# Second attention: the layer norm of x moves from VectorE to ScalarE, with a bias column from the Newton block

**Profile.** One profiled execution on the slowest core, in us unless ns is written; L12 is line 12 of the kernel. 1 busy time (PEld: TensorE's weight loads), 2 busy tenths in 40 slices (PEclk: granted clock), 3 DMA queues, 4 the chain that ended last, 5 costly groups with the idle time before them and its releaser, 6 DMA issues.

```text
span 1033.3 us, 23035 instructions
## 1 busy us (share of the span) xinstructions
PE 885.5 (86%) x7015; PEld 614.4 (59%) x7016; DVE 787.8 (76%) x1667; ACT 503.1 (49%) x1401; POOL 444.1 (43%) x408
## 2 busy tenths in 40 slices
PE   2999999998685799999999367898899999757776
PEld 1677777776462366666666235666566676535555
DVE  4799999998658466555444457999999888789996
ACT  3777777776235344444444243343334333155553
POOL 2212212121000643222231488899897444556664
PEclk9999999999795799999999778899999999969998
DMA  3000000052100111111111111000000000000000
GB/s 130 12 12 8 10 8 10 8 205 89 56 27 1 31 43 41 41 43 43 41 41 33 51 42 37 19 24 23 21 20 10 8 8 1 1 1 18 20 20 23
DMA packets 36514, 33.04 MB, mean 32 GB/s; under 512 B 6557, under 2 KB 33181, under 8 KB 36213
## 3 DMA queue, kind: packets, MB, share of 16 engines
q1 hardware_dynamic: 32117, 23.57, 7.1%
q0 software_dynamic: 4352, 8.92, 3.2%
HBM read 23.56 MB, written 8.91 MB: 31 GB/s over the span
## 4 chain that ended last, share of the span: by engine, by line
PE 61%; DVE 25%; issue 6%; POOL 4%; ACT 3%; DMA 1%; DVEq 1%; ACTq 0%; POOLq 0%
PE ps_tr L906 12%; PE ps_out L921 6%; PE ps_tr L781 6%; PE ps_nat L792 4%; DVE ps_nat L1430 4%; DVE down L1419 4%; PE ps_tr L1067 3%; PE ps_nat L914 3%; PE ps_out L802 3%; PE ps_tr L785 3%; PE ps_tr L975 3%; PE ps_tr L991 2%; PE ps_nat L1016 2%; PE ps_out L1007 2%; DVE head_sum L1424 2%
## 5 line engine op out<-in xcount | busy, mean ns | idle before, releaser
L570 ACT ACTIVATE probs<-ps_tr,neg_max 128x128 f32<-128x128 f32 x512 | 139.3, 387 | 57.3 <-DVE neg_max L1159 43.2
L455 POOL DMA_INDIRECT xg<-tok_z,slot_tok x72 | 70.4, 977 | 211.7 <-PE ps_in L897 134.4
L906 PE MATMUL ps_tr<-gate_up,xgT 128*128 x288 | 137.6, 601 | 2.1 <-ACT xgT L622 2.1
L427 POOL TENSOR_TENSOR slotted<-kT,slot_mask 128x512 f32<-128x512 f32 x32 | 33.3, 1042 | 194.3 <-ACT kT L557 194.3
L494 POOL TENSOR_TENSOR gate_up<-gate_up,head_sum 128x1280 f32<-128x1280 f32 x32 | 92.4, 2888 | 56.4 <-DVE gate_up L1445 56.4
L685 ACT ACTIVATE gate_up<-ps_tr 128x1024 f32<-128x1024 f32 x64 | 62.2, 1021 | 83.9 <-PE ps_tr L991 83.7
L1335 DVE COPY y_tile<-ps_out 128x128 f32<-128x128 f32 x72 | 21.0, 291 | 102.1 <-PE ps_out L921 102.1
L1159 DVE TENSOR_REDUCE neg_max<-ps_tr 128x4 f32<-128x512 f32 x128 | 82.1, 682 | 18.3 <-PE ps_tr L785 18.1
L622 ACT ACTIVATE xgT<-ps_in,beta,gamma 128x128 f32<-128x128 f32 x72 | 32.9, 457 | 126.8 <-PE ps_in L897 126.8
L1430 DVE TENSOR_REDUCE ps_nat<-ps_tr 128x64 f32<-128x1024 f32 x64 | 75.6, 1225 | 21.5 <-PE ps_tr L975 21.3
L1165 DVE COPY probs<-ps_nat 128x512 f32<-128x512 f32 x128 | 82.2, 683 | 4.6 <-PE ps_out L802 3.4
(11 more groups left out here) (219 smaller groups left out, 1988.8 us busy)
## 6 DMA issues: line engine op xcount, KB each, us to landing
sorted_y<-y_tile SPq DMA_DIRECT2D x72, 64.0 KB, 1.5
ctxT<-ctxT_dram SPq DMA_DIRECT2D x64, 64.0 KB, 1.8
gate_up<-gate_up_dram SPq DMA_DIRECT2D x1, 4096.0 KB
x_res<-x_dram SPq DMA_DIRECT2D x4, 512.0 KB, 5.7
down<-down_dram SPq DMA_DIRECT2D x1, 2048.0 KB
tok_z<-zn SPq DMA_DIRECT2D x8, 256.0 KB, 2.7
out_dram<-down SPq DMA_DIRECT2D x32, 64.0 KB, 1.6
xg<-tok_z,slot_tok POOLq DMA_INDIRECT x72, 2.4
```

The costliest lines, as they stand in the source:

```text
L570: ins = act.activation(probs_nat[:, s, j, :], ps_tr[:, s, j * P:(j + 1) * P], ACT.Exp, bias=neg_max[:, u % 2, 4 * s + j:4 * s + j + 1])
L906: pe.matmul(ps_tr[:, 2 * (u % 2) + half, :], xgT[:, u, :], gate_up[:, bass.ds(e, 1), half * F:(half + 1) * F].rearrange("p a f -> p (a f)" ...
```

**Timings so far.**

| what | value |
|---|---|
| median of 3 runs | 1040.03 us |
| the profiled execution's own time | 1035.07 us |
| its span | 1033.3 us |
| PE busy | 885.5 us (86%) |
| DVE busy | 787.8 us (76%) |
| ACT busy | 503.1 us (49%) |
| POOL busy | 444.1 us (43%) |
| share of the chain that ended last | PE 61%, DVE 25%, issue 6%, POOL 4%, ACT 3% |

**Computes.**

```python
def _layernorm(x, axis=-1, eps=1e-05):
    m = jnp.mean(x, axis=axis, keepdims=True)
    v = jnp.var(x, axis=axis, keepdims=True)
    return (x - m) / jnp.sqrt(v + eps)

# _L1_xattn_ref, 16 heads of 8
    q = jnp.einsum('bsd,ed->bse', qi, Wq)...   # k, v likewise from ctx_1024
    scores = jnp.einsum('bhqd,bhkd->bhqk', q, k) / math.sqrt(DK)
    attn = jax.nn.softmax(scores, axis=1)      # over the heads, not the keys
    x = jnp.einsum('bhqk,bhkd->bhqd', attn, v)
    out = jnp.einsum('bsd,ed->bse', x.transpose(0, 2, 1, 3).reshape(b, sq, H * DK), Wo)

    x = x + _L0_xattn_ref(_layernorm(x), ctx_1024, ctx_1024, mask, ...)
    x = x + _L0_ffn_ref(_layernorm(x), ...)    # 8 experts, 2 for each token, and a shared one
    x = x + _L1_xattn_ref(_layernorm(x), ctx_1024, ctx_1024, ...)
    x = x + _L1_ffn_ref(_layernorm(x), ...)    # quantised feed-forward
```

**Patch.** VectorE's layer norm of a batch becomes an activation of ScalarE, x * rstd + bias, and the bias -mean * rstd is a column of `once` that the Newton block writes in one more operation (k == NEWTON_SEM - 1). The Newton block of a later group waits, ahead of its seed, until ScalarE has used the rstd of the group before. On ScalarE the norm of batches 0 and 1 stands ahead of the steps; in a step it stands behind the projection copies, ahead of the weighing for i < 8, and behind the weighing for later i, where the weighing opens the step. ScalarE's steps of this stage are no longer a loop on the engine but written out, so the order is by step number also for the last weighings.

```diff
--- before.py
+++ after.py
@@ -29,7 +29,7 @@
 LEAD = RING + 1
 BY_VECTOR = 48
 NEWTON = 3
-NEWTON_SEM = 7 + 3 * NEWTON
+NEWTON_SEM = 8 + 3 * NEWTON
 LN_EPS = 1e-5
 MASKED = -1e30
 RSQRT_SEED = 1597463007.0
@@ -63,6 +63,13 @@
 def gather_batches(i):
     first = {0: [5, 6, 7], 1: [8, 9], 2: [10, 11], 3: [12, 13], 4: [14, 15], 5: [16, 17]}
     return first[i] if i in first else [b for b in [i + 12] if b < B]
+
+
+GROUP_END = {FIRST - 1: (0, FIRST), RING - 1: (FIRST, RING), 2 * RING - 1: (RING, 2 * RING)}
+for first_row in range(NEWTON_ROWS, B, NEWTON_ROWS):
+    GROUP_END[first_row + NEWTON_ROWS - 1] = (first_row, first_row + NEWTON_ROWS)
+NEWTON_DONE = {b: NEWTON_SEM * (n + 1) for n, (first_row, end_row) in enumerate(GROUP_END.values())
+               for b in range(first_row, end_row)}
 
 
 def known(n):
@@ -663,6 +670,16 @@
                     y_b = y[:, bass.ds(b, 1), :].rearrange("p a d -> p (a d)")
                     act.activation(y_b, y_b, ACT.Copy, scale=w[:, bass.ds(b, 1)]).then_inc(s1_scaled, 1)
 
+            def normalise1(b, u):
+                act.wait_ge(s1_newton, NEWTON_DONE[b])
+                wait_past(act, s1_xt_ps, b - RING + 1)
+                row = b % NEWTON_ROWS
+                act.activation(xn[:, u, :], x_res[:, b, :], ACT.Identity, bias=once[:, row:row + 1],
+                               scale=rstd[:, row:row + 1]).then_inc(s1_xn, 1)
+
+            for b in range(FIRST):
+                normalise1(b, b)
+
             def copy_xnT1(b, u):
                 act.wait_ge(s1_xt_ps, b + 1)
                 act.copy(xnT[:, u, :], ps_in[:, 0, 0:128]).then_inc(s1_xt, 1)
@@ -694,12 +711,15 @@
             def step_c(i, u):
                 if not known(i) or 6 <= i <= B + 5:
                     copy_oT(i - 6, (u - 6) % RING)
-                if not known(i):
-                    weigh_experts(i + STATS_AHEAD + 1, (u + STATS_AHEAD + 1) % RING)
+                if i >= STATS_AHEAD:
+                    for b in residual_batches(i):
+                        weigh_experts(b, b % RING)
                 if not known(i) or 1 <= i <= B:
                     copy_xnT1(i - 1, (u - 1) % RING)
                     project1(i - 1, (u - 1) % RING)
-                if known(i):
+                if FIRST <= i < B:
+                    normalise1(i, u)
+                if i < STATS_AHEAD:
                     for b in residual_batches(i):
                         weigh_experts(b, b % RING)
                 for half in range(2):
@@ -708,7 +728,8 @@
                 if not known(i) or 1 <= i <= B:
                     copy_v1(i - 1, (u - 1) % RING)
 
-            pipelined(act, step_c, B, 7, STATS_AHEAD + 1)
+            for i in range(B + 6):
+                step_c(i, i % RING)
 
 
             act.wait_ge(f_rows, 1)
@@ -1369,14 +1390,9 @@
                 dve.bn_stats(stats_ring[:, b % NEWTON_ROWS, :],
                              x_res[:, bass.ds(b, 1), :].rearrange("p a d -> p (a d)")).then_inc(s1_stats, 1)
 
-            group_end = {FIRST - 1: (0, FIRST), RING - 1: (FIRST, RING), 2 * RING - 1: (RING, 2 * RING)}
-            for first in range(NEWTON_ROWS, B, NEWTON_ROWS):
-                group_end[first + NEWTON_ROWS - 1] = (first, first + NEWTON_ROWS)
-            newton_done = {b: NEWTON_SEM * (n + 1) for n, (first, end) in enumerate(group_end.values()) for b in range(first, end)}
-
             def rstd_steps(last):
-                first, seen = group_end[last]
-                base = newton_done[last] - NEWTON_SEM
+                first, seen = GROUP_END[last]
+                base = NEWTON_DONE[last] - NEWTON_SEM
                 now = slice(first % NEWTON_ROWS, last % NEWTON_ROWS + 1)
                 mean, off, v, r = mean_var[:, now, 0], nt[:, now], veps[:, now], rstd[:, now]
 
@@ -1397,7 +1413,11 @@
                     elif k == 5:
                         ins = dve.tensor_scalar(v, v, LN_EPS, None, ALU.add)
                     elif k == 6:
+                        if first >= NEWTON_ROWS:
+                            dve.wait_ge(s1_xn, first)
                         ins = dve.tensor_scalar(r.bitcast(I32), v.bitcast(I32), -0.5, RSQRT_SEED, ALU.mult, ALU.add)
+                    elif k == NEWTON_SEM - 1:
+                        ins = dve.scalar_tensor_tensor(once[:, now], mean, -1.0, r, ALU.mult, ALU.mult)
                     elif k % 3 == 1:
                         ins = dve.tensor_tensor(off, r, r, ALU.mult)
                     elif k % 3 == 2:
@@ -1406,13 +1426,6 @@
                         ins = dve.scalar_tensor_tensor(r, off, 1.5, r, ALU.add, ALU.mult)
                     ins.then_inc(s1_newton, 1)
 
-            def normalise1(b, u):
-                dve.wait_ge(s1_newton, newton_done[b])
-                row = b % NEWTON_ROWS
-                wait_past(dve, s1_xt_ps, b - RING + 1)
-                x_b = x_res[:, bass.ds(b, 1), :].rearrange("p a d -> p (a d)")
-                dve.tensor_scalar(xn[:, u, :], x_b, mean_var[:, row, 0:1], rstd[:, row:row + 1], ALU.subtract, ALU.mult).then_inc(s1_xn, 1)
-
             def half_sums(b, u):
                 dve.wait_ge(s1_exp, 2 * b + 2)
                 wait_past(dve, s1_sum, b - 1)
@@ -1459,12 +1472,10 @@
                     split_max(i - 2, (u - 2) % RING)
                 if 3 <= i <= B + 2:
                     half_sums(i - 3, (u - 3) % RING)
-                if FIRST <= i < B:
-                    normalise1(i, u)
                 for b in residual_batches(i - 1) if i >= 1 else ():
                     residual_stats(b)
                 for b in residual_batches(i - 1) if i >= 1 else ():
-                    if b in group_end:
+                    if b in GROUP_END:
                         rstd_steps(b)
                 if 4 <= i <= B + 3:
                     invert_sums(i - 4, u)
@@ -1475,11 +1486,8 @@
             for b in range(LEAD):
                 first_residual(b)
                 residual_stats(b)
-                if b in group_end:
+                if b in GROUP_END:
                     rstd_steps(b)
-                if b == FIRST - 1:
-                    for n in range(FIRST):
-                        normalise1(n, n)
 
             for i in range(B + 7):
                 step_c(i, i % RING)
```

**Predicted.** VectorE was taken to bound the second attention's first two thirds, TensorE the last third. About 6 us won there, plus 1 at the beginning, less 1 for new operations: 1040.0 - 6 gives 1034 us, range 1029 to 1039.5.

**Effect.** New time over old: 0.9904, so faster.

In the first comparison the kernel after took 1027.88 us (median of 4 runs, 1027.37 to 1031.12) against 1039.85 us of before (1039.25 to 1040.86): a ratio of 0.9904, interval 0.9882 to 0.9927. Timed again later, it took 1030.6 us (7 runs, 1024.3 to 1034.26) against 1036.56 us (14 runs, 1034.41 to 1046.3): 0.991, interval 0.987 to 0.995. The times of one kernel differ by some 5 us along with the clock that TensorE was granted (a share of full speed, averaged over the execution): 14 of the 33 further executions of before had a mean clock of 0.939 or more and took 1034.4 to 1036.3 us, 14 had 0.931 to 0.933 and took 1039.5 to 1041.4 us.

What follows compares the result with a forecast made beforehand.

Steps and rivals of the forecast that it cites:

- VectorE sets the pace while gathers run, and TensorE after them: Second attention, about 590 to 910 us: VectorE bounds the first two thirds, TensorE the last third; nothing won behind 800 us.
- The price of the norm: Stretch from 660 to 780 us: 14 batches x 0.68 = 9.5 us of VectorE time freed, not all returned because TensorE becomes bound.
- The sum of 6 us: Gain counted for the VectorE-bound stretch from 660 to 780 us, after TensorE becomes the bound: about 6 us.
- The bound set beside it: Most that can be won in the second attention: TensorE's waits, 10.6 us for shift_lo and 5.5 us for the reciprocal.
- The beginning: Start of the second attention stage: 1 us more to be won.
- The added operation in the Newton block: One small VectorE operation in each of six Newton blocks, about 0.2 us each, together about 1 us lost.
- ScalarE has room: ScalarE's added activation, about 0.41 us a batch, fits into its idle time ahead of the two exponentials and costs nothing.
- The feared way to 1045 us: Chain crossing VectorE to ScalarE and back, xn delaying the weighing: 0.4 us in 20 batches, less 3 won; slower, chance 0.10.

**Why the prediction was right in its direction and short in its size.**

**The cause.** The time fell because VectorE, in seven steps of the second attention, was the engine that set the pace at 9.05 us a step, and without the layer norm TensorE sets it at 7.96 us. In such a step the norm of before took 1.16 us from its start to that of the next operation: it is 0.33 us long when alone and 1.06 us behind a GpSimd operation, and the next operation of VectorE, which waited on its semaphore, started 0.18 us later than it did without that wait (0.98 us). 7 x (9.05 - 7.96) = 7.6 us, and the stage went from 331.8 to 324.2 us (324.6 in a second trace); the gains and losses elsewhere in it, about 2.4 us each, cancel. Two runs split it: with that one wait moved a batch back and the norm left on VectorE, the stage took 327.3 us (4.5 us gained), and with the norm on ScalarE but a second, unread copy on VectorE, without such a wait, it took 327.1 us. In the seven steps alone, which took 63.4 us before and 55.9 after, both took 60.5 us: 2.9 us are the wait behind the norm, and 4.6 us the operation itself with what GpSimd added to it. The whole stage would say 4.5 and 2.8 us, but there chance comes in: both traces of after and the one with the wait moved have, behind one of the two later Newton blocks (the operations on VectorE that make the inverse standard deviation of eight batches), a step of some 9.4 us in which the clock fell, 1.6 us longer than without that fall, and the other traces have none there. The split by the seven steps is free of it.

**The operation's own length isn't what cost.** An additional statistics operation of 0.28 us per batch in the norm's old place left the kernel at 1026.45 us, no slower than without it (1027.88 and 1030.6 us in two comparisons). It reads the same 128x128 tile, and its length was 0.28 to 0.29 us whatever GpSimd did. In the seven steps, 55.8 us against 55.9, it cost nothing. The trace shows turns being taken: the half sums ended 1.09 us behind GpSimd's operation, GpSimd's spread ended about 1 us behind the half sums, and the norm ended 0.09 us behind the spread. By the Trainium skill, SBUF — State Buffer, "Who interferes with whom", VectorE and GpSimd share a pair of SBUF ports that one instruction holds to its end; it counts a tensor_scalar with its operands in SBUF among those that can need it, as well as a tensor_tensor with both inputs in SBUF against a GpSimd operation that reads SBUF, and says that an operation with one SBUF input, outside the modes that use both ports, does not contend. The trace agrees on all three: norm 0.33 to 1.06 us, half sums 1.29 to 2.47 us, statistics 0.27 to 0.30 us throughout.

**The point that VectorE sets the pace while gathers run, and TensorE after them: right in the main.** While gathers ran, VectorE set it in seven of some 14 steps; the others took 7.8 to 8.6 us already or held a Newton block. From 700 to 720 us VectorE's 19.52 of 20 us became 18.33 and TensorE's 18.16 became 19.66. Behind 800 us next to nothing was won, as said: the steps there are 7.96 us in both kernels, but for one with a Newton block (10.56 us before, 10.23 after) and 0.36 us at the stage's end.

**The price of the norm, the mean of 0.68 us a batch over 14 batches, less a third for TensorE: mis-sized.** This is the step that failed. The mean mixes batches in which VectorE had time to spare, and the norm cost nothing whether it took 0.33 us or, in two steps of 7.96 and 8.06 us, 1.06 us, with seven in which VectorE was the pace and the norm cost 1.16 us from start to start. The sum of 6 us should have been 7 steps of 1.09 us, the difference to TensorE's pace. Start-to-start times show the wait; the lengths of the operations don't. The bound set beside it, the 16.1 us that TensorE waited for shift_lo (VectorE's last operation of the maximum) and for the reciprocal, did not measure the gain either: 12.7 us of such waits were left (8.7 and 4.0), 3.4 us fewer, with 7.6 us won, as TensorE came earlier to the Newton step and waited 2.32 us there where it had waited 0.89.

**The beginning: about right. The added operation in the Newton block: its 1 us did not show.** The forecast had 1 us won at the stage's start and 1 us lost to the added operation. From the exponential of weight2 to the first shift_lo the stage took 31.4 us before and 31.2 after, and the next six steps 62.0 and 60.7 us (60.5 in the second trace of after); the step behind them gave back 0.7 us. So some 0.7 us were won. The later steps with a Newton block went from 13.27 to 12.99 and from 10.56 to 10.23 us; the small operation isn't seen in them.

**That ScalarE has room: right.** Its norm took 0.50 us, not 0.41, and the idle time ahead of its exponentials was still 56.8 us over 48. The new order there alone, with the norm on VectorE, gave 1038.48 us against 1040.31 us, no difference that can be told from none. The feared way to 1045 us, a chain that crosses to ScalarE and back, did not come about: no wait of VectorE for ScalarE's norm stands among its idle times.

**The time: 1034 us was forecast with a range down to 1029; 1027.88 us was measured first, 1.1 us below it.** The stage explains 7.6 of the 12 us between those first medians. The rest agrees with TensorE's clock, of which the prediction said nothing: the kernel before took 1034.4 to 1036.3 us at a mean clock of 0.939 or more and 1039.5 to 1041.4 us at 0.931 to 0.933, and by its times its first median lay in the second kind. The traces show how large that can be: outside the stage, the kernel with the wait moved back took 1037.6 - 327.3 = 710.3 us, some 98 of them with the clock at its lower level (1.2 GHz), the kernel after 705.1 us, 81 of them so, and the kernel before 701.5 us, 73 of them so. The second comparison gave 6 us between the medians, and its 1030.6 us lies inside the range. So that the first time fell outside it is in part chance, and so is how near the forecast 6 us come to the second difference: by the stage, they were 1.6 us too few. What decides the clock in stages that both kernels share was not tried.

**What to carry to other kernels.**

Price an operation that leaves an engine by the steps in which that engine sets the pace, and from its start to the next start, since what it waits for and what waits behind it go with it; a mean over the stage hides both. Look for waits of an engine on the operation that it issued just before: moving one such wait back by one batch gave 2.9 us in the seven slow steps here, of the 7.5 us that the whole change gave in them, and 4.5 us in the stage. And when VectorE and GpSimd are both full, choose what stays on VectorE by whether it is held up by GpSimd, not by its length: 0.28 us of statistics was free where 0.33 us of norm was not.

**What the runs showed of the hardware.**

A VectorE operation that waits on the semaphore of the one just ahead started 1.16 us after it, and without that wait 0.97 to 0.98 us, with both operations of the same kind and length: 0.18 to 0.19 us for the wait. Where the first operation took 0.33 us, it was the same: 0.44 us with the wait, 0.26 without. The Trainium skill, VectorE: DVE Perf Modes, "The DRAIN you can't avoid", has a chain of eight copies take the same time with a semaphore after each as with one at the end; here the wait on it cost time, and the measurement decides.

A saving of 0.19 us in a step was worth 2.9 us in the seven slow steps and 4.5 us in the stage, not 7 x 0.19 = 1.3 us, because it also changed how many steps ran in the slow rhythm and how long the steps with and behind a Newton block took. An added operation even went with the shortest stage of all (321.5 us). So a difference of 3 us in such a stage says little of the cost of one operation unless the steps are looked at one by one.

TensorE's granted clock fell to 0.5 (1.2 GHz) between 741 and 746 us of the kernel after, behind the Newton step at whose end TensorE had waited 2.3 us for VectorE, and the step in which this fell took 9.38 us. In the second trace of the same kernel TensorE waited 2.3 us at the same place, the clock did not fall there and the step took 7.77 us; it fell behind the next Newton block instead (at 809 to 813 us), and that step took 9.45 us where the first trace had 7.77. So one such fall cost 1.6 to 1.7 us, and its place was not fixed. The windows (clock third from the end) of the first trace and of the second:

```profile
740.00:760.00 20.00, 19.01 (x170) 12.74 (x171) 16.31 (x26) 8.57 (x21) 18.69 (x14) 0.91 0.07 20
...
740.00:760.00 20.00, 17.46 (x175) 12.10 (x174) 18.44 (x26) 7.89 (x20) 18.76 (x14) 1.00 0.07 20
```

GpSimd is held up in its turn. The operation with which it issues a gather takes 0.94 to 0.99 us in most cases, and 1.79 us when it started while VectorE's half sums ran: it then ended 0.85 or 0.86 us behind the end of the half sums, in the kernel after and in the one with the additional statistics alike.
